# First attention: the rotated query channels of a pair of heads in three full tiles, folded key weights, scores in a buffer of their own

## The edit

The 2 x 192 query channels of a pair are put in another order (`CHANNELS`), so that they fill three tiles of 128 partitions: tiles 0 and 1 hold channels c and c+96 of both heads (c under 64), tile 2 holds the rest, c in its partitions 0 to 63 and c+96 in 64 to 127. `W_kr` and `W_qr` are folded first, for both heads at once, into `G` (64 + 64 rows), and the keys come from `G` and the padded context in three products of 512 columns. Scores leave PSUM into `SCORE`, no longer into `PROB`; exponentials, sums and the turning of the probabilities move to other places in the step.

```diff
-                KR = split(ctx, "KR", [R, 2, B * L])
-                C = split(ctx, "C", [P, 2, KD, CQ])
-                U = sbuf(ctx, "U", [ROT, 2, 2, B, 2 * L])
+                G = split(ctx, "G", [P, 2 * CQ])
+                C = split(ctx, "C", [P, KD, 2 * CQ])
+                U = sbuf(ctx, "U", [P, 3, B, 2 * L])
...
-                RP = sbuf(ctx, "RP", [ROT, 4, 2, HALF])
-                RS = sbuf(ctx, "RS", [ROT, 2, 2, HALF])
+                RP = sbuf(ctx, "RP", [P, 3, 2, HALF])
+                RS = sbuf(ctx, "RS", [P, 2, 2, HALF])
+                SCORE = sbuf(ctx, "SCORE", [P, 2, HALF])
...
+                        def add_rest(p):
+                            pool.wait_ge(rope_mul, MULS * p + MULS)
+                            pool.tensor_tensor(RP[:, 2, :, :], RP[:, 2, :, :], RS[:, 0, :, :], ALU.add).then_inc(rope_add, 1)
...
+                        def mul(p, g, fresh=False):
+                            src = by_place(QB[:, 2 * g:2 * g + 2, :])
...
+                        def mul_rest(p, fresh=False):
+                            dve.tensor_tensor(by_place(RP[:, 2, :, :]), by_place(QB[:, 0:2, :]), COS[:, 2, :].unsqueeze(1).broadcast_to((P, B, S)), ALU.mult).then_inc(rope_mul, 1)
+                            dve.wait_ge(rope_add, ADDS * p + 2)
+                            for a, b in ((slice(0, 64), slice(64, P)), (slice(64, P), slice(0, 64))):
+                                dve.tensor_tensor(by_place(RS[a, 0, :, :]), by_place(QB[b, 0:2, :]), SIN[b, 2, :].unsqueeze(1).broadcast_to((64, B, S)), ALU.mult).then_inc(rope_mul, 1)
...
                         def step(p, age=..., last=False):       # VectorE
-                            if age > 1:
-                                sums(p - 2)
                             mul(p, 0, age < 1)
+                            key_value_weights(p)
                             mul(p, 1, age < 1)
-                            if age > 1:
-                                at_low(p - 2)
-                            chain(p, KEY_W)
-                            mul(p, 2, age < 1)
-                            mul(p, 3, age < 1)
+                            mul_rest(p, age < 1)
                             if not last:
-                                chain(p + 1, QUERY_W)
+                                query_weights(p + 1)
                             if age > 0:
                                 shift(p - 1, age < 2)
+                                sums(p - 1)
+                            if age > 1:
+                                at_low(p - 2)
...
                         def query(p, g, first=False):           # TensorE
                             for q in range(2):
+                                t, half = (q, g) if g < 2 else (2, q)
                                 for k in range(KD):
-                                    last = mm3(pe, QB[0:ROT, 2 * half + q, :], both(lambda i: C[i][:, h, k, ROT * q:ROT * (q + 1)]),
+                                    last = mm3(pe, QB[:, 2 * (g % 2) + q, :], both(lambda i: C[i][:, k, P * t:P * (t + 1)]),
                                                both(lambda i: xt[i][:, k, half * HALF:(half + 1) * HALF]), first=k == 0, last=k == KD - 1)
...
+                        def key_value_weights(p, age):
+                            if age > 1:
+                                pe.wait_ge(shifted, p - 1)
+                            if age > 2:
+                                pe.wait_ge(at_lo, p - 2)
+                            mm3(pe, TR[:, 0, 0:2 * CQ], both(lambda i: w(O_KR, P, i)), both(lambda i: w(O_QR, 2 * CQ, i))).then_inc(gy_ps, 1)
...
+                        def keys(p, t):
+                            mm3(pe, TR[:, t % 2, :], both(lambda i: G[i][:, P * t:P * (t + 1)]), both(lambda i: KVB[i][:, :, :].rearrange("p b l -> p (b l)"))).then_inc(keys_ps, 1)
...
+                        def turn(p, last=False):
+                            pe.wait_ge(normed, p + 1)
+                            if not last:
+                                pe.wait_ge(shifted, p + 2)
...
                         def step(p, age=..., last=False):       # TensorE
-                            query(p, 0)
+                            query(p, 0, age < 1)
                             if age > 0:
-                                score(p - 1, 2)
-                            query(p, 1, age < 1)
-                            if age > 1:
-                                turn(p - 2)
-                            query(p, 2)
-                            key_weights(p, age > 1)
-                            if age > 0:
-                                score(p - 1, 3)
-                            keys(p)
-                            query(p, 3)
+                                score_rest(p - 1)
+                            key_value_weights(p, age)
+                            query(p, 1)
+                            keys(p, 0)
+                            keys(p, 1)
+                            query(p, 2)
+                            keys(p, 2)
                             if not last:
                                 query_weights(p + 1)
                             if age > 0:
-                                pe.wait_ge(chain_hi, N_CHAIN * p + N_CHAIN)
                                 turn_scores(p - 1)
                             score(p, 0, age < 1)
                             score(p, 1, age < 1)
+                            if age > 1:
+                                turn(p - 2)
                         steps(pe, step)
-                        score(NP - 1, 2)
-                        turn(NP - 2)
-                        score(NP - 1, 3)
-                        pe.wait_ge(at_lo, NP - 1)
-                        turn_scores(NP - 1)
-                        turn(NP - 1)
+                        score_rest(NP - 1)
+                        pe.wait_ge(at_lo, NP - 2)
+                        turn_scores(NP - 1, False)
+                        turn(NP - 2)
+                        turn(NP - 1, True)
```

More of the change, by code:

```diff
@@ L49 @@
 O_CQ = O_WQ + 2 * D
+O_KR = O_CQ + 2 * CQ
+O_QR = O_KR + P
+O_CK = O_QR + 2 * CQ
+O_WO = O_CK + 2 * P
+PAIR_END = O_WO + 2 * D
+CHANNELS = (*range(0, 64), *range(ROT, ROT + 64), *range(64, ROT), *range(ROT + 64, CQ))
 F_QR = 0
@@ L320, in latent_rope, with w, mixed, made @@
                 at_hi, at_lo = sem(ctx, "at_hi"), sem(ctx, "at_lo")
-                N_CHAIN, N_LOW = 6, 4
-                def w(c, n, part, rows=P):
-                    return WS[part][0:rows, c:c + n]
+                MULS, ADDS = 7, 5
+                def w(c, n, part):
+                    return WS[part][:, c:c + n]
                 def both(f):
                     return f(0), f(1)
[L331 to L342, removed]
+                def mixed(part, h):
+                    return C[part][:, :, :].rearrange("p k n -> p (k n)").rearrange("p (c h i) -> p h c i", h=2, i=32)[:, h, :, :]
+                def made(h):
+                    return QB[:, 2 + h, 0:KD * CQ].rearrange("p (c i) -> p c i", i=32)
+                def gy_slot(k, p, part):
+                    return (TR[:, 0, 0:2 * CQ], G[part][:, :]) if k == 0 else (TR[:, 1, 0:D], Y[part][:, bass.ds(p * D, D)])
                 def steps(eng, step):
-                    for p in range(2):
+                    for p in range(3):
                         step(p, age=p)
-                    with eng.Fori(2, NP - 1) as p:
+                    with eng.Fori(3, NP - 1) as p:
                         step(p)
@@ L404, in high, with query_weights, key_value_weights, scores @@
                         def high(p, c, first=False):
-                            a = slice(0, ROWS[c])
                             if c == 0:
                                 act.wait_ge(w_in, 16 * (p + 1))
-                            if not first:
[L409 to L416, removed]
+                                if not first:
+                                    act.wait_ge(c_ps, 2 * p)
+                            elif not first:
+                                act.wait_ge(gy_ps, 2 * p)
+                            act.activation(WS[0][:, SECTIONS[c]], W[:, SECTIONS[c]], ACT.Copy).then_inc(w_hi[c], 1)
+                        def query_weights(p):
+                            for h in range(2):
+                                act.wait_ge(c_ps, 2 * p + h + 1)
+                                act.activation(mixed(0, h), made(h), ACT.Copy).then_inc(c_hi, 1)
+                        def key_value_weights(p):
+                            for k in range(2):
+                                src, dst = gy_slot(k, p, 0)
+                                act.wait_ge(gy_ps, 2 * p + k + 1)
+                                act.activation(dst, src, ACT.Copy).then_inc(gy_hi, 1)
+                        def keys(p, t):
+                            act.wait_ge(keys_ps, 3 * p + t + 1)
+                            act.activation(U[:, t, :, :].rearrange("p b l -> p (b l)"), TR[:, t % 2, :], ACT.Copy).then_inc(keys_out, 1)
```

(153 more changed lines are left out.)

123 lines of the change are left out of this document (55 added, 68 removed).

## The computation

```python
q_hk  = (hidden_q @ Wq.T).reshape(b, s, 16, 128)
q_big = einsum('bshk,hkq->bshq', q_hk, w_kc_q)          # 192 channels a head
q_big = q_big * cos_q + rotate_half(q_big) * sin_q      # channel c turns with c +- 96
kv_r  = kv_c * cos_k + rotate_half(kv_c) * sin_k        # 64 channels
q_r   = einsum('bshq,hqr->bhsr', q_big, W_qr)           # 192 -> 64
k_r   = einsum('bld,hdr->bhlr', kv_r, W_kr)             # 64 -> 64
attn  = softmax(einsum('bhsr,bhlr->bhsl', q_r, k_r))
ctx_c = einsum('bhsl,bld->bhsd', attn, kv_r)
out   = einsum('bhsd,hkd->bshk', ctx_c, w_kc_kv).reshape(b, s, 2048) @ Wo.T
```

## Baseline

| | |
|---|---|
| time, median of 3 runs (lowest to highest) | 1135.55 us (1129.02 to 1139.58) |
| the profiled execution: its time / its span | 1130.11 us / 1128.3 us |
| TensorE matmul busy | 954.7 us (85%) |
| VectorE busy | 620.1 us (55%) |
| GpSimd busy | 464.6 us (41%) |
| ScalarE busy | 339.5 us (30%) |
| mean granted TensorE clock | 0.913 |

### One profiled run, no edit

One profiled execution on the slowest core, in us unless ns is written; L12 is line 12 of the kernel. 1 busy time (PEld: TensorE's weight loads), 2 busy tenths in 40 slices (PEclk: granted clock), 3 DMA queues, 4 the chain that ended last, 5 costly groups with the idle time before them and its releaser, 6 DMA issues. The chain is left out here.

```text
span 1128.3 us, 14543 instructions
## 1 busy us (share of the span) xinstructions
PE 954.7 (85%) x4653; PEld 705.9 (63%) x4653; DVE 620.1 (55%) x1104; ACT 339.5 (30%) x597; POOL 464.6 (41%) x354
## 2 busy tenths in 40 slices
PE   2999999869769999999967976779437979899996
PEld 2777778659556666666656965657325755465664
DVE  5466667635753333344267979779587844122221
ACT  2233433222203333333333333244214422111211
POOL 2577677400316777776331211154064302322222
PEclk9999999959669999999988997889757979999998
DMA  6411110000773553475632010000100039232210
GB/s 219 154 40 40 39 49 30 1 1 1 291 279 74 83 82 67 80 143 66 171 118 76 1 33 1 1 0 1 42 1 0 1 147 388 76 70 40 43 33 10
DMA packets 38223, 84.38 MB, mean 75 GB/s; under 512 B 9693, under 2 KB 27485, under 8 KB 35518
## 3 DMA queue, kind: packets, MB, share of 16 engines
q1 hardware_dynamic: 21982, 64.23, 16.2%
q0 software_dynamic: 16176, 19.31, 10.6%
HBM read 70.84 MB, written 20.68 MB: 81 GB/s over the span
## 5 line engine op out<-in xcount | busy, mean ns | idle before, releaser
L2329 PE MATMUL ffn_GU<-ffn_W,ffn_XTB 128*128 x252 | 92.0, 488 | 1.2 <-DVE ffn_XTB L2238 1.0
L2222 DVE TENSOR_TENSOR ffn_GB<-ffn_GU,ffn_BIAS 128x352 f32<-128x352 f32 x63 | 33.0, 524 | 98.9 <-PE ffn_GU L2329 91.8
L2038 POOL DMA_INDIRECT kept_MARKED<-scratch_rows,kept_IDX x63 | 62.2, 987 | 57.0 <-DMA scratch_rows<-ffn_WEIGHT 32.1
L1813 PE MATMUL ffn_GU<-ffn_W,ffn_XTB 128*128 x184 | 85.0, 604 | 0.0
L1633 POOL DMA_INDIRECT out_x<-ffn_YB,ffn_XB x23 | 35.8, 1557 | 117.6 <-DVE ffn_YB L1762 115.7
L2360 PE MATMUL ffn_DN<-ffn_W,ffn_HT 128*128 x252 | 77.1, 405 | 0.0
L483 DVE TENSOR_TENSOR attn_RP<-attn_QB,attn_COS 96x1024 f32<-96x1024 f32 x32 | 39.0, 1218 | 48.9 <-PE attn_QB L95 48.8
L2329 PEld LDWEIGHTS ffn_GU<-ffn_W,ffn_XTB 128*128 128x128 f32 x252 | 43.6, 191 | 34.4 <-issue 20.9
L1840 PE MATMUL ffn_DN<-ffn_W,ffn_HT 128*128 (+1 forms) x248 | 58.9, 380 | 4.1 <-issue 3.3
L589 PE MATMUL attn_ST<-attn_RP,attn_U 96*128 96x256 f32 x256 | 60.8, 387 | 0.0
L2078 ACT ACTIVATE ffn_HG<-ffn_GB 128x176 f32<-128x176 f32 x63 | 22.0, 349 | 118.9 <-DVE ffn_GB L2222 78.1
(11 more groups left out here) (489 smaller groups left out, 2506.5 us busy)
## 6 DMA issues: line engine op xcount, KB each, us to landing
ffn_W<-in_f_w SPq DMA_DIRECT2D x9, 1536.0 KB, 6.5
ffn_W<-in_f_w SPq DMA_DIRECT2D x16, 608.0 KB, 17.2
attn_W<-in_L_pairs SPq DMA_DIRECT2D x8, 1088.0 KB, 5.0
scratch_rows<-in_rows_empty SPq DMA_DIRECT2D x1, 2967.0 KB, 13.9
ffn_XB<-scratch_rows SPq DMA_DIRECT2D x23, 129.0 KB, 2.1
ffn_BIAS<-in_f_bias SPq DMA_DIRECT2D x1, 2816.0 KB, 14.9
kept_STAGE<-in_f_w SPq DMA_DIRECT2D x1, 2048.0 KB, 8.2
kept_STAGE<-in_L_pairs SPq DMA_DIRECT2D x2, 768.0 KB, 6.9
```

The costliest lines, as they stand in the source:

```text
L1813: last = pe.matmul(GU[:, m, :], x, weights(e, k * 2 * HID3 + m * HID3, HID3), start=k == 0, stop=k == KD - 1)
L2038: pool.indirect_dma_start(XB[:, i % NB, :], None, DR["rows0"][:, :], bass.IndirectOffsetOnAxis(ap=IDX[:, i:i + 1], axis=0)).then_inc(rows_ ...
L2329: last = pe.matmul(GU[:, n % 2, 0:2 * HID], XTB[:, i % 2, k * P:(k + 1) * P], flat[:, bass.ds(e * WIDTH0 + k * 2 * HID, 2 * HID)], start=k ...
```

## Measured

The edit saved 3.5% of the run time.

The changed kernel takes 1094.53 us (median of 4 runs, 1091.23 to 1095.42) beside 1133.13 us (4 runs, 1129.02 to 1139.58) for the kernel before. The ratio is 0.9652, with a 95% interval of 0.9626 to 0.9679: faster by 3.5%.

What follows compares the result with a forecast made beforehand. The prediction took TensorE to bound the eight steps of the first attention; about 24 us from seven steps and about 6 us from the tail were summed as -31 us, giving 1105 us, range 1094 to 1120.

Steps and rivals of the forecast that it cites:

- TensorE bounds the steps: Eight steps of the first attention: TensorE busy 24.39 us of a 24.5 us step, so work leaving its queue shortens the step.
- A removed query unit is worth 2.85 us: Query work of each pair: one of four units goes, twelve 512-column matmuls taking 2.85 us from start to start.
- four score products 1.7: Score work of each pair: 4 of 16 products go, worth about 1.7 us, as 8 take about 3.3 us.
- the keys cost 0.5: Keys and weights in each step: 24 matmuls of 256 columns become a mix worth 28.5, adding 0.5 us.
- TensorE's work falls by 4.1 us to 20.4: One step on TensorE: net work 4.1 us less, giving a step of 20.4 us before any new wait.
- A new chain on VectorE holds up the turn of the probabilities by 0.5 to 1 us: After the third query unit: three products, two splits and the shift's two passes on VectorE precede the turn, costing 0.5-1 us.
- the step becomes about 21 us: One step of the first attention: about 21 us once VectorE's delay of the turn is counted.
- Seven steps save about 24 us: Loop of the first attention: seven steps, each shortened to about 21 us, save about 24 us.
- The time of 1157 us: Whole kernel if the clock falls to 0.75: a step would take 27 us and the kernel about 1157 us.
- The tail gives 6 us: Last pair's tail: scores no longer wait behind the turn of pair 6, worth about 6 us more.
- The sum, -31 us to 1105 us: Whole kernel: savings of the steps and the tail sum to -31 us, predicting 1105 us.
- The strongest way to end slower, a lower clock from the new waits: Each step's new waits let TensorE's clock fall, to 0.75 for about 1157 us; chance of ending slower 0.03.

## Afterwards

### Why the kernel got faster, and where the prediction was right and wrong

The main cause: TensorE had next to no idle time in the steps of the first attention (busy for 24.39 of a 24.5 us window), and each pair's 384 query channels went through it in four tiles of 96 where three of 128 hold them. A matmul of 512 columns starts 0.23 us after the one before it with 96 output channels and with 128 alike, so a quarter of the query matmuls, twelve a pair, was paid for without need. With twelve such matmuls put back into the changed kernel, the step went from 21.05 to 23.77 us and the kernel from 1094.5 to 1116.3 us. That is 22 of the 39 us. The Trainium skill says in "TensorE: Matmul & The Clock Gate", "Step-by-step: what each phase is for", that the columns of the moving operand go in one per cycle and that a weight load takes time by its number of columns. The trace agrees that the number of output channels doesn't lengthen the matmul: 0.23 us for 512 columns at either width. That is some 8% above the 0.213 us that one column per cycle of 2.4 GHz would give, an estimate from the page's rule. Weight loads took 162 ns for 96 columns and 188 ns for 128: they grow with the columns, but by 16% for a third more of them, and they overlap the matmuls.

The rest: a quarter of the score matmuls went too. A group of four costs 1.75 us where nothing hides it (measured by doing one group twice). The stretches of the score products shrank by only 1.47 us, as the group in front of the new wait is counted to its end, 0.35 us later than to the next start. The folded keys cost 0.48 us more a step, since the last key products are three of 512 columns where there were four of 256. The three query units that are left take some 0.8 us a step less than the same three before: the four units shrank by 3.54 us together, and one put back costs 2.72. They stand behind other work now: the first matmul of a unit was followed by the second after 0.42, 0.42, 0.31 and 0.31 us before, and is after 0.32, 0.24 and 0.23 us now. These shares are read from the two timelines; neither the folded keys nor the new order inside the loop was run alone. And the order behind the loop gave 7 to 8 us: 7.0 with the old order put back into the changed kernel, 7.8 with the new order and the separate score buffer in the kernel before.

Point by point:

- *TensorE bounds the steps* (24.39 of 24.5 us busy at full clock): right. With only the separate score buffer and the new order behind the loop, seven steps took 169.06 us for 169.17; with a query unit put back into the changed kernel, each of the eight steps took 2.7 to 2.8 us more.
- *A removed query unit is worth 2.85 us, four score products 1.7, the keys cost 0.5; TensorE's work falls by 4.1 us to 20.4*: nearly right. The three terms measured 3.54, 1.47 and 0.48 us, and the work fell by 4.5 us, from 24.53 to 20.03. The 2.85 was the quickest of the four units in the trace before; the others took 2.96, 2.96 and 3.13 us, and all three that remain are quicker than 2.85. Nothing in the forecast stood for that.
- *A new chain on VectorE holds up the turn of the probabilities by 0.5 to 1 us, and the step becomes about 21 us*: right. The turn waits 1.02 us for the shift (the subtraction of the maximum) on VectorE, and the step is 21.05. That it is a wait, and not a gap in the records, was shown by 1.75 us of score work added in front of it: the step grew by 0.52 us and the wait was gone. The step came out right partly by luck: 0.4 us too little saved on TensorE, and the wait at the upper end of its range.
- *Seven steps save about 24 us*: this is the step that failed. Seven times the steady saving was taken for the whole loop, and the first step was put at nothing without a reason. All eight pairs run the shortened work. With the score products that end each step as marks, the stretch from the first query matmul to the first mark, which is the first step, got 2.88 us shorter (1.02 us of it is idle time that the kernel before had in front of its first key products, and the changed kernel has not), and the seven intervals between marks 26.84. Nor are the seven alike: the wait begins only behind the third mark, where the first turn stands, so the first two intervals saved 4.43 and 5.55 us (in the second a turn of 0.8 us has also moved behind the mark), four saved 3.46 to 3.50 and the last 2.93. Together the eight steps saved 29.7 us and not 24. The time of 1157 us that the prediction gave for a lower clock comes out with eight steps (1135.55 us and 8 x 2.7), so there it counted all of them.
- *The tail gives 6 us*: right in its mechanism, short by 1.5 us; it measured 7.55. The prediction said that the last score products would no longer stand behind the turn of pair 6 (the last pair but one), and gave no sum for the 6 us. In the kernel before, that turn waited 3.39 us. With the new order the score products start 5.4 us earlier in the tail than with the old, and run in 1.89 us instead of 3.62. The order alone measured 7.0 and 7.8 us in the two runs named above.
- *The sum, -31 us to 1105 us*: 24 and 6 are 30, taken from the 1135.55 us of three runs; measured were 38.6 us between the medians, 1133.13 and 1094.53. What the sum lacks is 2.9 us in the first step, 2.8 in the seven intervals, 1.5 in the tail, and 1.44 us before the first query matmul, which the runs don't let the change claim. That matmul started at 28.1 to 29.6 us in four profiled kernels with the change (28.34, 28.27, 28.11 and 29.59), and at 29.78 and 29.15 in two without it, so the two groups overlap.
- *The strongest way to end slower, a lower clock from the new waits*: it didn't come. The granted clock is 1.00 from 34 to 185 us, with an idle microsecond in each step from the third on. Only in front of that was it 0.50: the matmuls of the very first unit started every 0.43 us and not every 0.23, all twelve of them, where in the kernel before the first nine did.

### What to carry to other kernels

Where TensorE has no idle time, count its matmuls by their moving columns and look at how full the partitions are: here, work on 96 of 128 partitions took as long as on 128, on TensorE (96 and 128 output channels, 0.23 us for 512 columns), on VectorE (1218 and 1220 ns for 1024 elements) and within 1% on GpSimd (1281 and 1292 ns for 512 elements). When a loop's step is priced, price the first step and the steps in which the pipeline is not yet full too, by marks that stand in all of them. What a pipelined loop leaves for its end is a chain of its own: work that the last result needs should not queue behind a wait that belongs to the result before it.

### What the runs showed of the hardware

From the third step on, TensorE idled for 1.02 us once a step, and its granted clock stayed at 1.00. In the tail it fell to the lower of its two levels, 1.2 GHz for 2.4 (0.50 from 198.23 to 202.76 us): a turn of eight transposes took 1.94 us there and 1.06 at full clock. What preceded the slow turn was, in the changed kernel, idle time of 0.94, 0.83 and 2.67 us between the products of the tail; with 0.78 and 2.58 us of idle time, in the kernel before with the new tail, the turn still took 1.09 us. So behind waits of the same kind the turn took 0.85 us longer in one kernel than in the other; that this lengthened the tail is not shown (16.47 and 16.20 us).

A rotation product that swaps the partition halves (64 partitions read, the other 64 written) took 1222 ns, as long as one of 128 partitions in place. Two of them therefore cost twice a full one; in the changed kernel these two, 2.48 us together, stand in the chain that ends the wait.
